# A graph network on one core: broadcast loads in pieces, and the fold of the sort's ranks on TensorE

**Profile.** How to read it: one execution, slowest core, us unless ns; L and a number is a source line. 1 busy time by engine, 2 the same in 40 slices (tenths; PEclk the granted TensorE clock), 3 DMA queues, 4 the chain that set the end, 5 groups by cost and what they waited for, 6 DMA issues and landing times.

```text
span 3842.9 us, 141254 instructions
## 1 busy us (share of the span) xinstructions
PE 3230.8 (84%) x62784; PEld 3076.7 (80%) x62784; DVE 2371.5 (62%) x2669; ACT 1314.9 (34%) x2884; POOL 942.2 (25%) x905
## 2 busy tenths in 40 slices
PE   0767999999996888888888876888888888899998
PEld 0657999999996888887877776777777777789898
DVE  8985676676776999998999875344334343411122
ACT  0016777777773000000000004444444444400000
POOL 5587200000002365564645530000000000001100
PEclk9977999999996999998999988999999999999999
DMA  4316777777785688888777854566566655689897
GB/s 114 100 44 203 274 284 276 270 277 268 278 291 215 275 344 336 322 342 339 282 284 297 332 217 125 152 160 168 155 160 166 158 155 156 171 316 344 294 384 315
DMA packets 268515, 926.37 MB, mean 241 GB/s; under 512 B 96850, under 2 KB 161608, under 8 KB 229676
## 3 DMA queue, kind: packets, MB, share of 16 engines
q1 hardware_dynamic: 231608, 897.99, 65.8%
q0 software_dynamic: 14400, 14.77, 1.5%
q10 hardware_dynamic: 21912, 4.88, 0.6%
HBM read 666.80 MB, written 251.36 MB: 239 GB/s over the span
## 4 chain that ended last, share of the span: by engine, by line
issue 36%; PE 27%; DVE 22%; DVEq 5%; POOLq 4%; POOL 2%; DMA 1%; ACT 1%; SPq 1%; ACTq 0%
PE ps L1326 13%; PE ps L1299 6%; PE ps L1369 5%; DVE operand_room L2176 5%; DVE operand_room L2185 3%; DVE operand_room L2191 3%; DVEq L2193 3%; PE ps L1479 2%; DVE operand_room L544 2%; DVE operand_room L541 2%; POOL stream L848 2%; DMA a_counts<-stream 1%; POOLq L527 1%; DVE junk L1655 1%; POOLq L531 1%
## 5 line engine op out<-in xcount | busy, mean ns | idle before, releaser
L1326 PE MATMUL ps<-operand_room 64*128 64x50 bf16 (+1 forms) x18750 | 636.6, 221 | 43.8 <-DVE operand_room L1896 19.1
L1326 PEld LDWEIGHTS ps<-operand_room 64*128 64x128 bf16 x18750 | 614.3, 163 | 70.1 <-POOLq L533 15.8
L1374 PE MATMUL ps<-stream,node_room 125*64 125x125 f32 x10000 | 565.8, 273 | 11.3 <-DVEq L2078 6.7
L1374 PEld LDWEIGHTS ps<-stream,node_room 125*64 125x64 f32 x10000 | 542.2, 137 | 19.7 <-DVEq L2078 6.9
L1042 ACT CAST stream<-ps 128x500 bf16<-128x500 f32 (+2 forms) x700 | 431.1, 633 | 224.8 <-PE ps L1326 185.9
L1042 ACT COPY stream<-ps 128x500 f32<-128x500 f32 (+2 forms) x700 | 421.8, 619 | 0.0
L1551 PE MATMUL ps<-operand_room,stream 125*128 125x64 bf16 x5025 | 338.3, 197 | 63.3 <-issue 46.2
L1180 ACT ACTIVATE stream<-ps 128x320 f32<-128x320 f32 x500 | 220.0, 440 | 495.9 <-PE ps L1554 495.6
L1569 PE MATMUL ps<-stream 128*64 128x125 f32 x5000 | 355.7, 290 | 37.4 <-issue 31.8
L1479 PE MATMUL ps<-operand_room 128*125 128x128 bf16 x3300 | 246.7, 238 | 161.1 <-DVEq L2193 161.1
L1479 PEld LDWEIGHTS ps<-operand_room 128*125 128x125 bf16 x3300 | 232.6, 153 | 179.4 <-DVEq L2193 173.9
(11 more groups left out here) (289 smaller groups left out, 4874.3 us busy)
## 6 DMA issues: line engine op xcount, KB each, us to landing
stream<-a_weights SPq DMA_DIRECT2D x100, 3125.0 KB, 15.9
a_weights<-stream SPq DMA_DIRECT2D x500, 312.5 KB
stream<-a_counts SPq DMA_DIRECT2D x100, 1562.5 KB, 8.9
stream<-sorted_edges SPq DMA_DIRECT2D x67, 1400.0 KB
a_counts<-stream SPq DMA_DIRECT2D x500, 156.2 KB
node_room<-sorted_edges SPq DMA_DIRECT2D x33, 1400.0 KB
stream<-sorted_edges SPq DMA_DIRECT2D x67, 162.5 KB
node_room<-sorted_edges SPq DMA_DIRECT2D x33, 162.5 KB
```

The costliest lines, as they stand in the source:

```text
L1326: ins = pe.matmul(out if step == 0 else out[:, 1:2], low[s][rows_a, :, t], planes[s][rows_a, t // TI, what, :, t % TI], start=step == 0, s ...
L1374: ins = pe.matmul(ps_sum[SUM_BANK[MATRIX[k]][b]][half:half + D, 0:Q], tab_in_of(k)[0:Q, h, :], a[0:Q, h, :], start=h < 2, stop=h >= NPP - 2)
```

**Old kernel.**

| | before |
|---|---|
| median of 3 runs | 3851.94 us (3843.24 to 3853.21) |
| the profiled execution | 3844.73 us, span 3842.9 us |
| TensorE matmul busy | 3230.8 us (84%) |
| VectorE busy | 2371.5 us (62%) |
| ScalarE, GpSimd busy | 1314.9 us (34%), 942.2 us (25%) |
| mean granted TensorE clock | 0.936 |
| 1240 to 2240 us (sort): VectorE busy, clock, DMA | 900.98 us, 0.94, 310 GB/s |
| 2330 to 3300 us (edge layer): TensorE busy, clock, DMA | 799.26 of 970 us, 0.93, 160 GB/s |

**Computes.**

```python
x = _layernorm(x + L0(x, src, dst))                 # mean of neighbours, one linear layer
x = _layernorm(x + L1(x, edge_weight, src, dst))    # two weighted, degree-normed sums
x = _layernorm(x + L2(x, edge_weight1, src, dst))   # per edge, below
x = _layernorm(x + L3(x, edge_index))               # two mean-aggregating layers

# L2, the edge layer
x = jnp.concatenate([h[src], h[dst], e], axis=1)
m = jax.nn.relu(x @ W1 + b1) @ W2 + b2
h_new = jax.ops.segment_sum(m, dst, num_segments=h.shape[0])
```

**Change tried.** The broadcast load of a chunk is issued in five pieces rather than two, of which four wait each for one more unit of the chunk two before; the load of the three value rows goes first. In the sort the scan writes a buffer of its own, the product with the one-hot plane is taken from there, and the sum over the 50 source blocks is 50 matmuls with an identity that accumulate in PSUM, in place of seven adds on VectorE; the reduction of the base counts goes ahead of the first half. One product of L1B moves to another PSUM bank to make room.

```diff
-    EVEN_Q = P - 16
+    PIECES = [(0, 32), (32, 64), (64, 96), (96, 112), (112, Q)]
...
-        hot_src = [in_room(operand_room, room(TPAD * NPP // 2), TPAD * NPP, BF16).rearrange("p (s t) -> p s t", t=TPAD)
-                   for _ in range(2)]
+        hot_src = in_room(operand_room, room(TPAD * NPP // 2), TPAD * NPP, BF16).rearrange("p (s t) -> p s t", t=TPAD)
+        places = in_room(operand_room, room(TPAD * NPP // 2), TPAD * NPP, BF16).rearrange("p (s t) -> p s t", t=TPAD)
...
+        ps_rank = bank(7)[:, 0:TILES + 1]
...
-        def fold(eng, b):
-
-            places, pair = hot_src[b % 2], hot_pair[b % 2]
-            ranks = places[:, :, 2:TPAD].rearrange("p s (u t) -> p s u t", t=2)
-            eng.tensor_tensor(ranks, ranks, pair.rearrange("p u s t -> p s u t"), ALU.mult)
-            eng.drain()
-            for to, n, of in ((0, 25, 25), (0, 12, 12), (0, 6, 6), (0, 3, 3), (0, 1, 1), (2, 1, 24)):
-                eng.tensor_tensor(places[:, to:to + n], places[:, to:to + n], places[:, of:of + n], ALU.add)
-                eng.drain()
-            eng.tensor_tensor(run_rank[b % 2].unsqueeze(1), places[:, 0:1, 2:TPAD], places[:, 2:3, 2:TPAD], ALU.add)
-            eng.drain()
...
                 rows_of = sorted_d[b].rearrange("(h i) r -> h (i r)", h=2)[h]
-                for lo, hi in ((0, EVEN_Q), (EVEN_Q, Q)):
-                    sp.dma_start(to[lo:hi, :], rows_of[0:HW].partition_broadcast(hi - lo)).then_inc(unit_in[c % HRING], 16)
                 sp.dma_start(to[Q:P, 0:HW // 2], rows_of[HW:HW * VALS // 2].rearrange("(i w) -> i w", i=VALS - 2))\
                   .then_inc(unit_in[c % HRING], 16)
+                for n, (lo, hi) in enumerate(PIECES):
+                    if c >= HRING and 1 <= n < UPC:
+                        sp.wait_ge(unit_ps, UPC * (c - HRING + 1) + n)
+                    sp.dma_start(to[lo:hi, :], rows_of[0:HW].partition_broadcast(hi - lo)).then_inc(unit_in[c % HRING], 16)
...
+            def sort_fold(b):
+
+                pe.wait_ge(places_rdy, b + 1)
+                if b:
+                    pe.wait_ge(rank_used, b)
+                for c in range(NPP):
+                    ins = pe.matmul(ps_rank, ident_b, places[:, c, 2:TPAD], start=c == 0, stop=c == NPP - 1)
+                ins.then_inc(rank_ps, 1)
...
                     if n:
                         sort_half(s - 1, 1)
+                    if s < NPE:
+                        sort_fold(s)
                     if s + 1 < NPE:
                         sort_base(s + 1)
...
-            def sort_counts(b):
+            def sort_bases(b):
                 v.wait_ge(base_ps, b + 1)
                 with nc.allow_low_precision("counts up to 128"):
-                    v.tensor_reduce(hot_src[b % 2][:, :, 1], ps_base.rearrange("p (s t) -> p s t", t=2), AX.X, ALU.add)\
+                    v.tensor_reduce(hot_src[:, :, 1], ps_base.rearrange("p (s t) -> p s t", t=2), AX.X, ALU.add)\
                      .then_inc(base_used, 1)
-                v.drain()
-                places = hot_src[b % 2].rearrange("p s t -> p (s t)")
-                v.tensor_tensor_scan(places, run_mask, places, 0.0, ALU.mult, ALU.add)
-                v.drain()
-                fold(v, b)
+
+            def sort_counts(b):
+                v.drain()
+                v.tensor_tensor_scan(places.rearrange("p s t -> p (s t)"), run_mask,
+                                     hot_src.rearrange("p s t -> p (s t)"), 0.0, ALU.mult, ALU.add)
+                v.drain()
+                v.tensor_tensor(places[:, :, 2:TPAD], places[:, :, 2:TPAD], hot_src[:, :, 2:TPAD], ALU.mult)
+                v.drain()
+                v.sem_inc(places_rdy, 1)
 
             def sort_vals(b, h):
                 if h == 0:
+                    v.wait_ge(rank_ps, b + 1)
+                    v.tensor_copy(run_rank, ps_rank).then_inc(rank_used, 1)
                     if b:
                         v.wait_ge(half_ps, 2 * b)
+                    v.drain()
...
                 s = n // 2
+                if n % 2 and s + 1 < NPE:
+                    sort_bases(s + 1)
                 if n % 2:
                     sort_vals(s, 0)
                     if s + 1 < NPE:
```

More of the change, by code:

```diff
@@ L227, in build_program @@
         slot_sb = in_room(operand_room, room(NPP), 2 * NPP, BF16).rearrange("p (s t) -> p s t", t=2)
-        run_rank = [in_room(operand_room, room(TCOL), TILES + 1, BF16) for _ in range(2)]
+        run_rank = in_room(operand_room, room(TCOL), TILES + 1, BF16)
         assert at <= NPP // 2 * 3 * D // 2 * 3
@@ L276, in build_program @@
         rank_iota = in_room(junk, P + HALF + P // 2 + 13, 2 * P, BF16).rearrange("p (r t) -> p r t", t=2)
-        assert P + HALF + P // 2 + 13 + P <= BLOCKS
+        ident_b = in_room(junk, 2 * P + HALF + P // 2 + 13, P, BF16)
+        assert P + HALF + P // 2 + 13 + P + P // 2 <= BLOCKS
         NB = NPP + 1
@@ L447, in build_program @@
         vals_used = sem("vals_used")
+        places_rdy = sem("places_rdy")
+        rank_ps = sem("rank_ps")
+        rank_used = sem("rank_used")
         base_rdy = sem("base_rdy")
@@ L535, in split, with prod_of @@
                 eng.sem_inc(signal, 1)
-        def fold(eng, b):
-            places, pair = hot_src[b % 2], hot_pair[b % 2]
-            ranks = places[:, :, 2:TPAD].rearrange("p s (u t) -> p s u t", t=2)
-            eng.tensor_tensor(ranks, ranks, pair.rearrange("p u s t -> p s u t"), ALU.mult)
-            eng.drain()
-            for to, n, of in ((0, 25, 25), (0, 12, 12), (0, 6, 6), (0, 3, 3), (0, 1, 1), (2, 1, 24)):
-                eng.tensor_tensor(places[:, to:to + n], places[:, to:to + n], places[:, of:of + n], ALU.add)
-                eng.drain()
-            eng.tensor_tensor(run_rank[b % 2].unsqueeze(1), places[:, 0:1, 2:TPAD], places[:, 2:3, 2:TPAD], ALU.add)
-            eng.drain()
+        def prod_of(k, mode, j):
+            if k == L1B and mode == "linear" and j == GT - 1:
+                return ps_t[0:Q, 0:P]
+            return ps_o[0:Q, j * P:(j + 1) * P]
         def pieces_out(jj, g):
@@ L574, in loads_of @@
         def loads_of(c):
-            return 16 * sum(3 + (a % 2 == 0) for a in range(c % HRING, c + 1, HRING))
+            return 16 * sum(1 + len(PIECES) + (a % 2 == 0) for a in range(c % HRING, c + 1, HRING))
         def both(eng, run):
@@ L1079, in turned_to_sb, with table_to_sb @@
                              .rearrange("p (j c) -> p j c", c=P)[:, :, 0:Q]).then_inc(turned_sb, 1)
-            def table_to_sb(k, g):
+            def table_to_sb(k, g, mode="linear"):
                 act.wait_ge(prod, count(WITH_CAT, k, g))
-                act.copy(grp(tab1, g), ps3(ps_o, 2 * D)[:, :, 0:D]).then_inc(prod_tab, 1)
+                if k == L1B and mode == "linear":
+                    act.copy(grp(tab1, g)[:, 0:GT - 1], ps3(ps_o, 2 * D, GT - 1)[:, :, 0:D])
+                    act.copy(grp(tab1, g)[:, GT - 1], prod_of(k, mode, GT - 1)[:, 0:D]).then_inc(prod_tab, 1)
+                else:
+                    act.copy(grp(tab1, g), ps3(ps_o, 2 * D)[:, :, 0:D]).then_inc(prod_tab, 1)
             def nodes(k, g, mode):
@@ L1095, in nodes @@
                 if k in TAB_ACT:
-                    table_to_sb(k, g)
+                    table_to_sb(k, g, mode)
                 if k in (L0, L2, L3B):
@@ L1411, in turn_rows @@
                         pe.wait_ge(turned_sb, done)
+                    if k == L1B and mode == "linear":
+                        pe.wait_ge(prod_used, done)
                     pe.sem_inc(pe_go, 1)
@@ L1435, in product @@
                         elif k == L1B:
-                            ins = pe.matmul(ps_o[0:Q, j * P:(j + 1) * P], catT[0:D, j, 0:Q], wab[:, :],
+                            ins = pe.matmul(prod_of(k, mode, j), catT[0:D, j, 0:Q], wab[:, :],
                                             start=True, stop=True)
@@ L1538, in unit @@
                         pe.wait_ge(prod_used, count(WITH_CAT, L1B, GROUPS - 1))
+                        pe.wait_ge(rank_used, NPE)
                     if w == UPC:
@@ L2126, in dst_half @@
                 v.wait_ge(prod_tab, count(TAB_ACT, L1B, g))
-                v.tensor_tensor(grp(keep, g), ps3(ps_o, 2 * D)[:, :, D:2 * D], row_bc(ROW_B1), ALU.add)
+                if mode == "linear":
+                    v.tensor_tensor(grp(keep, g)[:, 0:GT - 1], ps3(ps_o, 2 * D, GT - 1)[:, :, D:2 * D],
+                                    row_bc(ROW_B1, GT - 1), ALU.add)
+                    v.tensor_tensor(grp(keep, g)[:, GT - 1], prod_of(L1B, mode, GT - 1)[:, D:2 * D],
+                                    rows[0:Q, ROW_B1, :], ALU.add)
+                else:
+                    v.tensor_tensor(grp(keep, g), ps3(ps_o, 2 * D)[:, :, D:2 * D], row_bc(ROW_B1), ALU.add)
                 v.drain()
@@ L2145, in sort_tables @@
                 v.wait_ge(dense_done, NPP)
+                v.tensor_copy(ident_b, ident[:, :])
                 v.tensor_copy(later, later_f)
@@ L2149, in sort_tables @@
```

(25 more changed lines are left out.)

**After the run.** The edit saved 4.0% of the run time.

The kernel takes 3693.41 us (median of 4 runs, 3685.55 to 3698.45) against 3847.85 us before (4 runs): a ratio of 0.9596, with a 95% interval of 0.9572 to 0.9621. The profiled execution took 3685.55 us, with a span of 3683.8 us and a mean granted clock of 0.953. The forecast was 3690 us.

What follows compares the result with a forecast made beforehand. VectorE was taken to close the sort's loop, and TensorE in the edge layer to stall behind the broadcast load. 3852 us less 50 (sort), 93 (stalls) and 20 (clock) gave about 3690 us, range 3590 to 3830.

Steps and rivals of the forecast that it cites:

- 113 us (edge layer): Edge layer: 93 us from shorter TensorE standstills plus perhaps 20 us from a clock no longer lowered after each standstill.
- 50 us (sort): Sort in the two weighted passes: 1.0 us kept per step over 50 steps, by moving VectorE's folding to TensorE.
- Gaps in the edge layer: Edge layer: TensorE stands still 65.2 and 59.1 us, unnamed by the profile, its instructions queued behind the 1.6 MB load.
- if 75% goes: Edge layer: 75% of TensorE's 124 us of unexplained standstill disappears with paced load pieces, 93 us.
- Pieces against pacing: Edge layer: quarter pieces of the broadcast load, each issued after a unit, let TensorE's instructions through sooner; 93 us.
- The clock: Edge layer: the clock is lower after each TensorE standstill; fewer standstills give perhaps 20 us more.
- The last piece's slack: Edge layer: the last piece of a paced broadcast load still has a chunk's time to spare.
- The fold: Sort: fifty small TensorE matmuls replace some 2.4 us of VectorE folding per step, costing half of at most 3.3 us.
- the sort's sum: Sort: about 2.4 us per step leaves VectorE, but new waits and TensorE work leave 1.0 us, 50 us over 50 steps.
- Which engine sets the sort now: Sort: VectorE closes the loop before; with two dense blocks, two halves and a fold per step, TensorE nearly becomes the limit.

**Why the prediction was right in its sum, and where its steps missed.**

The main cause of the gain is in two halves of about the same size. In the edge layer it is the waits between the pieces of a load: with the same pieces issued at once the edge layer takes 1196.8 us, and with the waits 955.0. The waits let TensorE's own instructions, which queue behind the loads, through sooner: its unnamed gaps fall from 167.5 us before to 105.1. Against the two-piece load of before (1047.6 us) the paced load brings 92.6 us in the two traces (four kernels with paced loads took 948.5 to 973.4 us there, two without 1033.3 and 1047.6). In the sort it is the work taken off VectorE, which brings 65.9 us. Either part alone brought 80.7 and 77.2 us in runs, 157.9 together, and the whole change 154.4.

**The size of the whole.** The forecast was 3690 us and the kernel takes 3693.4, but the two stages were 113 us (edge layer) + 50 us (sort) in the forecast and are 93 + 66 us in the traces. One came out 20 us short and the other 16 us over; that the sum is so close is luck.

**Gaps in the edge layer: the cause was right, its size was not.** The prediction read the unnamed gaps of TensorE as a queue behind the 1.6 MB load. With only 32 of the 125 partitions loaded from the fourth chunk on, the gaps of the stage fall from 105.1 to 9.6 us and the stage from 955.0 to 827.7: the loads make the gaps. The step that failed is "if 75% goes", 93 of the 124 us that the two largest rows of unnamed gaps had: in those two rows the gaps went from 135.7 to 88.0 us over the whole stage, 35% less. All gaps together went from 167.5 to 105.1. What is left comes from the loads too, as the run with 32 partitions shows; the packets of the pieces take 0.90 of the DMA engines' time in the stage, those of the two-piece load 0.59.

What waits behind the load is TensorE's own instructions, and the traces show it. The Trainium skill ("Runtime: NRT & Kernel Launch", Instruction fetch mechanics) says that an engine's instructions come in blocks of 16 KB, 256 at a time, over a DMA queue of its own. The trace agrees in number: in the edge layer before, TensorE ran 20,088 matmuls and 20,090 weight loads, which is 157 blocks of 256 (159 with its waits), and the instruction queue carried 160 packets and 2.62 MB, 16.4 KB each.

```profile
q8 instruction: 160, 2.62, 1.3%
```

The gaps themselves show it in place and time. In the edge layer before, TensorE stood still 85 times for over 0.5 us, 172.7 us in all. 81 of these gaps (165.1 us) stand at places in its stream that lie whole multiples of 256 instructions apart (call 256 such instructions a block), and 81 of the 85 ended between 1 and 2 us after a packet of the instruction queue had ended (a time picked at random does so in 15 of 100 cases). The next fence has two such gaps, 256 instructions apart (127 matmuls, 127 weight loads and two waits), and the window between them; the packet before the first ran from 2345.59 to 2346.82 us, inside the gap.

```profile
2348.36 0.22 PE L1554 MATMUL ps<-edge_room,node_room 128*128 128x64 bf16 x2 [2.99 <-issue]
...
2357.43 0.25 PE L1554 MATMUL ps<-edge_room,node_room 128*128 128x64 bf16 x3 [2.88 <-issue]
...
2348.36:2357.40 9.04, 6.18 (x127) 5.83 (x127) 4.05 (x3) 3.12 (x6) 0.00 (x0) 0.81 0.63 154
```

The packet is late because it starts late. From TensorE's entry into a block to the start of the packet with the next one the median is 3.2 us before, 2.3 us with the paced pieces, 3.8 us with the pieces at once and 0.4 us with 32 of the 125 partitions; the packet itself takes 1.2 to 1.5 us in all four.

**Pieces against pacing.** The prediction named the two in one breath, as pieces of a quarter that are each issued after a unit. They work against each other: five pieces at once cost 163.5 us against two pieces at once (1196.8 against 1033.3 us, with the same sort), and the waits give 241.8 us back. The values' load also goes first in both kernels with five pieces; that was not tried by itself.

**The clock: right in kind, too small.** The prediction put the lower clock after the gaps at 20 us. The same 20,088 matmuls are busy 866.2 us at a granted clock of 0.93 before, 831.0 us at 0.97 after, 800.5 us at 0.98 with a third of the load, and 918.5 us at 0.88 with the pieces at once. The clock has two levels in the traces. In the edge layer before, TensorE was granted the lower one, 1.2 GHz, for 143 us in 39 stretches, and all but the first of them began inside one of those gaps or right behind it; after the change it is 64 us in 16 stretches, again all but the first. So the clock falls behind gaps, but not after each, as the prediction had it: behind 38 of 85 before and 15 of 67 after. Here is such a stretch, behind the first gap of the fence above, and the one after it:

```profile
2348.50:2351.90 3.40, 3.40 (x59) 3.31 (x58) 1.77 (x1) 1.82 (x4) 0.00 (x0) 0.50 1.05 255
2351.90:2358.70 6.80, 3.92 (x95) 3.56 (x92) 3.58 (x3) 2.28 (x6) 0.00 (x0) 1.00 0.31 73
```

Gaps cost twice: while they last, and in the slower matmuls behind them. After the change the second cost is 35.2 us lower, more than half as much as the 57.4 us of standing still that went.

**The last piece's slack: right.** The prediction said that the last piece still has a chunk's time to spare. VectorE waits much longer for the loads (from 174 to 428 us in the stage), but that wait is mostly idle time of an engine that isn't the limit: TensorE's wait for the one-hot chunks that VectorE makes of the loads grew from 19.5 to 30.1 us only.

**The fold: right.** The prediction put the fifty matmuls that replace VectorE's adds at half of 3.3 us a step, and expected VectorE to wait for what stands behind them. They cost 1.41 us, and VectorE's wait for what stands behind them grew, from 28.4 us (for the half) to 126 us in the stage. With one matmul in place of fifty the sort falls by 49 us, so most of the fold's 70 us is on the path.

**What the sort's sum left out.** It counted 1.0 us a step, 50 us, and the sort gave 66. VectorE's product after the scan fell from 1.71 to 1.05 us, because it reads the plane that lies in the same order as the scan's output; the prediction didn't count it. With the strided order of before put back in that product the sort takes 19.8 us more, so the fold and the new order of the waits account for the other 46 us, close to the 50 of the forecast.

**Which engine sets the sort now.** The prediction said that TensorE nearly becomes the limit. It is busy 923.0 of 977.5 us. But when the product was made 34 us longer, 20 us came through to the stage: the limit passes from one engine to the other within the steps, and work taken off either still pays in part.

**What to carry to other kernels.**

A gap that the profile can't explain, on an engine with a long unrolled stream, is worth comparing with the landing of large loads: cutting the bytes of the loads in one experiment tells whether they belong together, and counting the instructions from gap to gap (here 256, or a multiple) tells whether the engine stands still for its own instructions. Here the waits between the pieces helped and not their number: cut up and still issued at once, the load was 163.5 us worse than in two pieces, so the pieces need a wait on the consumer's progress. When work moves from the busiest engine to another that waits for it in the same step, expect part of the time that was taken off, and price the part that arrives on the other side: here 168 us of folding and products (135.7 us of adds with their gaps, and 32.6 us of the product) became 66.

**What the runs showed of the hardware that was not expected.**

- While large loads are under way, TensorE stands still for its own instructions. In the edge layer before, 165.1 of its 172.7 us of gaps over 0.5 us lie whole multiples of 256 instructions apart. With five paced pieces it is 95.7 of 111.0 us, with five pieces at once 261.8 of 270.7, and with 32 of the 125 partitions loaded 3.3 of 20.5.
- The same bytes in more DMAs cost more packet time, and it is the data rows that take longer. With three more DMAs for each of 98 loads, 294 in all, there are 4,704 more packets of 4 bytes (16 for each), but these take 0.02 us each. The 12,250 broadcast rows of 12.8 KB take 0.74 us each on average with two pieces, 1.07 us with five at once and 1.05 us with five paced, and that is 236 to 249 us of what the packet time grew from 606 to 847 (paced) and 863 us (at once). One piece of 32 partitions alone took 0.79 us a row. Why the rows take longer is not shown.
- The order in which VectorE reads an operand, in the same type and size, moved a product of 128x1700 bf16 from 1.05 to 1.71 us: all in the scan's order, against walking in pairs with the one-hot plane read across a stride. Putting the pairs back gave 1.71 us again, although the output stayed in its new buffer, and it was the same for both of the buffers that the plane alternates between, so it is the order, not the buffer.
